# Edge features split block by block in rings of three, and second-layer loads issued a block or more ahead

**Profiler page.** The page is one execution under the profiler, slowest core; times in us unless marked ns, Lnnn a source line. Parts: engine busy times, 40 slices in busy tenths (PEclk is TensorE's granted clock), DMA queues, the critical chain, the costliest instruction groups (busy, mean ns, idle before and its releaser), DMA issues.

```text
span 866.9 us, 21216 instructions
## 1 busy us (share of the span) xinstructions
PE 729.8 (84%) x5172; PEld 433.4 (50%) x5173; DVE 733.1 (85%) x1672; ACT 680.4 (78%) x1141; POOL 30.3 (3%) x55
## 2 busy tenths in 40 slices
PE   4699999999999999933397899888898888998885
PEld 4465555555555555523254555455454544554552
DVE  6999999999999999875497877778696977887895
ACT  4499999999999999614487877778786877877782
POOL 2400000000000000103000000000000000000001
PEclk9999999999999999967599999899998999998999
DMA  4666766676677667416546555465646555454744
GB/s 124 202 208 233 247 229 230 235 242 233 223 242 241 227 225 242 128 30 179 140 114 179 148 156 146 130 163 146 171 128 178 154 153 154 136 161 128 185 122 143
DMA packets 97835, 152.88 MB, mean 176 GB/s; under 512 B 21016, under 2 KB 86749, under 8 KB 97810
## 3 DMA queue, kind: packets, MB, share of 16 engines
q1 hardware_dynamic: 95730, 146.92, 55.9%
q0 software_dynamic: 1840, 5.63, 2.2%
q10 hardware_dynamic: 240, 0.04, 0.0%
HBM read 93.33 MB, written 48.64 MB: 164 GB/s over the span
## 4 chain that ended last, share of the span: by engine, by line
PE 31%; DMA 9%; SPq 9%; issue 5%; DVE 5%; ACT 3%; ACTq 0%; DVEq 0%
PE ps L1318 24%; DMA hoh<-one_hots_kept 8%; PE ps L1307 5%; SPq L500 3%; SPq L511 2%; ACT habs L738 2%; PE ps L1380 1%; DVE vst L1147 1%; DVE yq L1151 1%; SPq L524 1%; SPq L522 1%; DMA message_parts<-reg 1%; SPq L518 1%; SPq L539 1%; SPq L532 0%
## 5 line engine op out<-in xcount | busy, mean ns | idle before, releaser
L1318 PE MATMUL ps<-hoh,vst 125*128 125x392 f16 x3300 | 597.1, 337 | 69.8 <-DMA hoh<-one_hots_kept 51.4
L1318 PEld LDWEIGHTS ps<-hoh,vst 125*128 125x128 f16 x3300 | 314.9, 100 | 322.1 <-DMA hoh<-one_hots_kept 60.3
L738 ACT ACTIVATE habs<-iota_hi,nodes 125x392 f32<-125x392 f16 x594 | 344.7, 637 | 3.0 <-DVE nodes L1036 2.3
L748 ACT ACTIVATE hoh<-habs 125x784 f16<-125x784 f32 (+1 forms) x330 | 264.3, 802 | 23.5 <-PE ps L1318 23.5
L1048 DVE TENSOR_SCALAR hoh<-iota_hi,nodes 125x392 f16<-125x392 f16 x726 | 195.6, 315 | 0.0
L1054 DVE TENSOR_TENSOR vst<-gparts,nodes 125x1280 f16<-125x1280 f16 x165 | 134.9, 818 | 0.0
L1054 DVE TENSOR_TENSOR vst<-mpart,nodes 125x1280 f16<-125x1280 f16 x165 | 134.9, 817 | 0.0
L1182 DVE TENSOR_TENSOR reg<-ps,reg 125x960 f32<-125x960 f32 x66 | 65.3, 989 | 76.3 <-ACT reg L761 74.7
L1307 PE MATMUL ps<-ywin,est 59*128 x825 | 75.9, 223 | 27.9 <-issue 27.8
L761 ACT COPY reg<-ps 125x960 f32<-125x960 f32 x66 | 53.7, 813 | 45.6 <-PE ps L1307 45.3
L1307 PEld LDWEIGHTS ps<-ywin,est 59*128 59x128 f16 x825 | 57.7, 94 | 57.6 <-issue 49.9
(11 more groups left out here) (181 smaller groups left out, 275.8 us busy)
## 6 DMA issues: line engine op xcount, KB each, us to landing
one_hots_kept<-hoh SPq DMA_DIRECT2D x165, 196.0 KB, 3.9
hoh<-one_hots_kept SPq DMA_DIRECT2D x165, 196.0 KB, 5.2
reg<-dst_scratch SPq DMA_DIRECT2D x35, 781.2 KB, 4.1
est<-eparts SPq DMA_DIRECT2D x105, 97.7 KB, 3.3
nodes<-nodes_kept SPq DMA_DIRECT2D x35, 212.5 KB, 3.4
raw<-in_edge_dram SPq DMA_DIRECT2D x36, 195.3 KB, 4.0
nodes_kept<-nodes SPq DMA_DIRECT2D x33, 212.5 KB, 4.3
efr<-in_edge_dram SPq DMA_DIRECT2D x35, 195.3 KB
```

The lines of the kernel that those rows point to most:

```text
L738: ins = nc.scalar.activation(habs[:, c, a, :], iota_hi[:], ACT.Abs, bias=hi8[:, i, t:t + 1], scale=-1.0)
L748: nc.scalar.activation(hoh[:, k, first:first + m, :], habs[:, c, 0:m, :], ACT.Relu, bias=1.0, scale=-1.0).then_inc(z.hoh_act, 1)
L1318: ins = nc.tensor.matmul(acc, vst[:, k, a, g, :], hoh[:, k, a, :], start=False, stop=False, skip_group_check=True)
```

**Starting point.**

| what | value |
|---|---|
| time, median of 3 (lowest to highest) | 870.74 us (868.21 to 872.77) |
| the profiled execution: its time, its span | 868.6 us, 866.9 us |
| busy: PE, DVE, ACT (share of the span) | 729.8 (84%), 733.1 (85%), 680.4 (78%) us |
| chain that ended last: PE L1318, DMA hoh<-one_hots_kept | 24%, 8% of the span |
| feature split: ACT L754 / DVE L1062, mean of one, x12 each, one for three blocks | 1853 / 2167 ns |
| load of two kept one-hot tiles, issue to landing, x165 | 5.2 us |

**Task.**

```python
# 3125 nodes x 16, 103125 edges (src, dst), 16 features an edge
def layer0(x, row, col):            # W_tp [16,16,16], weight [16,16], bias [16]
    messages = einsum('eu,ev,uvw->ew', x[row], x[col], W_tp)
    return zeros.at[row].add(messages) @ weight.T + bias
def layer1(x, edge, dst, src):      # kernel [16,256], bias [256]
    bond_mats = (edge_attr @ kernel + bias).reshape(E, 16, 16)
    msgs = einsum('eij,ej->ei', bond_mats, x[dst])
    return segment_sum(msgs, src, 3125)
x = layernorm(x + layer0(...))
x = layernorm(x + layer1(...))
```

**Modification.** The feature ring `raw`, the split and its semaphores go by single blocks instead of three blocks at once. SyncE's order in a block becomes: nodes for two blocks ahead, then the kept one-hots of the next block, chunk by chunk, each when the chunk of this block that holds the buffer has been scattered; after chunk 0 the masks and table three blocks ahead, after chunk 1 the split features three blocks ahead, after chunk 2 the raw features six blocks ahead. Before, a block issued masks and table two blocks ahead and then the kept one-hots of its own block. `kb` (weights used between the layers) moves to the other end of the one-hot tile, so that block 0's kept one-hots can be loaded before the second layer begins.

```diff
@@ -219,7 +219,7 @@
                 .rearrange("p (i l j) -> p i l j", i=C + 1, l=LO))
         kt = sb("kt", [128, C + 1, C], F32)
         kp = sb("kp", [128, 2, C + 1, C], F16)
-        kb = hflat[:, 0:2 * (C + 1) * LO * C].rearrange("p (k q l i) -> p k q l i", k=2, q=C + 1, l=LO)
+        kb = hflat[:, NK * CM * HI - 2 * (C + 1) * LO * C:].rearrange("p (k q l i) -> p k q l i", k=2, q=C + 1, l=LO)
         xt = sb("xt", [128, 2, A, NP], F16)
         mx = sb("mx", [128, 2], F32)
@@ -295,7 +295,7 @@
                 else:
                     self.tab_ready, self.tab_out, self.offs_in = sem("tab_ready"), sem("tab_out"), sem("offs_in")
                     self.mask_made, self.mask_out, self.mask_in = sem("mask_made"), sem("mask_out"), slots("mask_in")
-                    self.raw_in, self.e_high, self.e_low = sem("raw_in"), sem("e_high"), sem("e_low")
+                    self.raw_in, self.e_high, self.e_low = slots("raw_in"), sem("e_high"), sem("e_low")
                     self.edge_in, self.nodes_in = slots("edge_in"), slots("nodes_in")
                     self.kept_in = [sem(f"kept_in_{k}") for k in range(NK)]
                     self.p_ready, self.half_ready = sem("p_ready"), sem("half_ready")
@@ -492,20 +492,19 @@
                 sp.dma_start(ywin[3 * C + 2:NR, i, 0:WP, :], ywin[3 * C + 2:NR, 0, 0:WP, :]).then_inc(s_pats, 16)
             sp.wait_ge(s_ypad, 16)
-            def load_raw(j, u):
+            def load_raw(b, v, i):
                 z = L[1]
-                sp.wait_ge(z.e_low, u + 1)
-                sp.sem_inc(s_sp_waits, 1)
-                for i in range(U):
-                    sp.dma_start(raw[:, i, :],
-                                 edge_T.rearrange("c (b k n) -> b c k n", b=NB, k=FK)[bass.ds(j * U + i, 1), :, :, :]
-                                 .rearrange("o c k n -> (o c) k n")).then_inc(z.raw_in, 16)
-            def load_edges(n, i, v):
+                if v is not None:
+                    sp.wait_ge(z.e_low, v - 2)
+                    sp.sem_inc(s_sp_waits, 1)
+                sp.dma_start(raw[:, i, :], edge_T.rearrange("c (b k n) -> b c k n", b=NB, k=FK)[bass.ds(b, 1), :, :, :]
+                             .rearrange("o c k n -> (o c) k n")).then_inc(z.raw_in[i], 16)
+            def load_edges(v, i):
                 z = L[1]
-                sp.wait_ge(z.p_ready, n * NG + NG)
-                sp.sem_inc(s_sp_waits, 1)
-                sp.wait_ge(z.e_low, v + 2)
+                sp.wait_ge(z.p_ready, v * NG + NG)
+                sp.sem_inc(s_sp_waits, 1)
+                sp.wait_ge(z.e_low, v + 1)
                 sp.sem_inc(s_sp_waits, 1)
                 for at, part in ((0, 0), (C, 0), (2 * C + 2, 1)):
                     sp.dma_start(est[at:at + C, i, 0:BE].rearrange("c (k n) -> c k n", k=FK), eparts[:, part, i, :]
@@ -546,25 +545,35 @@
                 sp.sem_inc(s_sp_waits, 1)
                 sp.wait_ge(z.mask_out, r * 144 + 144)
                 sp.sem_inc(s_sp_waits, 1)
-                for i in range(2):
+                for i in range(U):
                     load_masks(i, r * NB + i, i)
+                sp.wait_ge(s_ytabh, (C // 2 + 1) * 16)
+                sp.wait_ge(s_ytabl, (C // 2 + 1) * 16)
+                for i in range(U):
                     load_table(i, i)
-            def step1(b, n, u, i, j, left):
-                z = L[1]
-                if i == 0:
-                    load_edges(n + 2, 2, u)
-                    load_raw(j + 1 if left >= U else 0, u + 1)
-                if i == 2:
-                    load_edges(n + 2, 1, u + 1)
-                if left >= 2:
-                    load_masks(b + 2, n + 2, (i + 2) % U)
-                    load_table(b + 2, (i + 2) % U)
+            def step1(b, n, i, left):
+                load_nodes(b + 2 if left >= 2 else 1 - left, n + 2, (i + 2) % U)
                 for k in range(NK):
-                    load_kept(b, n, k)
-                if i == 1:
-                    load_edges(n + 2, 0, u + 1)
-                load_nodes(b + 2 if left >= 2 else 1 - left, n + 2, (i + 2) % U)
+                    load_kept(b + 1 if left >= 1 else 0, n + 1, k)
+                    if k == 0 and left >= 3:
+                        load_masks(b + 3, n + 3, i)
+                        load_table(b + 3, i)
+                    if k == 1:
+                        load_edges(n + 3, i)
+                    if k == 2:
+                        load_raw(b + 6 if left >= 6 else 5 - left, n + 6, i)
+            def each_block1(r):
+                with sp.Fori(0, NJ - 2) as j:
+                    for i in range(U):
+                        step1(j * U + i, r * NB + j * U + i, i, NB)
+                for b in range((NJ - 2) * U, NB):
+                    step1(b, r * NB + b, b % U, NB - 1 - b)
             def move_offsets(count):
                 z = L[1]
@@ -581,12 +590,17 @@
                 sp.sem_inc(s_sp_waits, 1)
                 move_offsets(r + 2)
-            load_raw(0, 0)
+            for i in range(U):
+                load_raw(i, None, i)
             for i in range(2):
                 load_nodes(i, i, i)
             move_offsets(1)
-            for i in range(2):
-                load_edges(i, i, 0)
+            for i in range(U):
+                load_edges(i, i)
+                load_raw(U + i, U + i, i)
+            for k in range(2):
+                load_kept(0, 0, k)
             sp.wait_ge(s_yz, 1)
             for u in range(C // 2 + 1):
@@ -594,19 +608,27 @@
                 sp.wait_ge(s_yh, u + 1)
                 sp.dma_start(bass.AP(ytab_d.tensor, row * NTP * C, [[POS * C, NP], [NTP * C, rows], [1, POS * C]]),
                              ytab[:, row:row + rows, :, :].rearrange("p k n c -> p k (n c)")).then_inc(s_ytabh, 16)
+            sp.wait_ge(s_yp, C // 2 + 1)
+            for k in range(2, NK):
+                load_kept(0, 0, k)
             sp.wait_ge(s_ones, U * 16)
             sp.wait_ge(s_pats, 32)
-            sp.wait_ge(s_ytabh, (C // 2 + 1) * 16)
-            sp.wait_ge(s_ytabl, (C // 2 + 1) * 16)
             sp.wait_ge(s_ready1, 1)
-            over_passes(sp, L[1], first1, step1, last1)
             cnt = passes(sp, L[1])
-            sp.wait_ge(L[1].raw_in, cnt * (NJ * 48) + 48)
-            sp.sem_inc(s_sp_waits, 1)
+            with sp.Fori(0, cnt) as r:
+                first1(r)
+                each_block1(r)
+                last1(r)
...
@@ -748,10 +770,10 @@
                 nc.scalar.activation(hoh[:, k, first:first + m, :], habs[:, c, 0:m, :], ACT.Relu, bias=1.0, scale=-1.0
                                      ).then_inc(z.hoh_act, 1)
-            def split_high(v):
+            def split_high(u, i):
                 z = L[1]
-                act.wait_ge(z.raw_in, v * 48 + 48)
-                nc.scalar.activation(eparts[:, 0, :, :], raw[:], ACT.Copy, scale=escf[0:FP, 0:1]).then_inc(z.e_high, 1)
+                act.wait_ge(z.raw_in[i], u * 16 + 16)
+                nc.scalar.activation(eparts[:, 0, i, :], raw[:, i, :], ACT.Copy, scale=escf[0:FP, 0:1]).then_inc(z.e_high, 1)
             def copy_half(q, g):
                 z, m = L[1], len(GROUP_TILES[g])
@@ -809,7 +831,8 @@
             ins.then_inc(s_kb, 1)
             act.wait_ge(s_esc, 1)
             act.wait_ge(L[1].mask_out, 144)
-            split_high(0)
+            for i in range(U):
+                split_high(0, i)
             act.wait_ge(s_var, 1)
             nc.scalar.sqrt(st[:, 2, :], st[:, 1, :]).then_inc(s_std, 1)
             act.wait_ge(s_xt, A)
@@ -838,11 +861,12 @@
                     if k == 0:
                         highs(n, q + 1, 1)
-                    if i == 0 and k == 1:
-                        for e in range(U):
-                            act.wait_ge(L[1].edge_in[e], u * 48 + 48)
+                    if k == 1:
+                        u1, i1 = (u + 1 if i == U - 1 else u), (i + 1) % U
+                        act.wait_ge(L[1].edge_in[i1], u1 * 48 + 48)
                         act.sem_inc(s_act_waits, 1)
-                        split_high(u + 1)
+                        split_high(u1 + 1, i1)
                     if k == 2 and left:
                         copy_half(q + 2, 0)
                     if k == 3 and left:
@@ -851,6 +875,8 @@
                         copy_half(q + 3, 1)
             act.wait_ge(s_ready1, 1)
+            act.wait_ge(L[1].edge_in[0], 48)
+            split_high(1, 0)
             over_passes(act, L[1], first1, step1)
             act.wait_ge(L[1].acc_ready, 1)
             nc.scalar.activation(accs[:], acc, ACT.Copy, scale=outs[:, 0:1]).then_inc(s_accs, 1)
@@ -864,7 +890,6 @@
             dve.sem_inc(L[0].mask_ready, U)
             dve.sem_inc(L[0].woh_ready, U)
             dve.sem_inc(L[0].e_max, U)
-            dve.sem_inc(L[1].e_low, 1)
             for z in L:
                 dve.sem_inc(z.v_ready, CR)
             for s in (L[1].min4_ready, L[1].min2_ready, L[1].msg_ready, L[1].ml_ready):
@@ -1056,10 +1081,10 @@
```

(73 more changed lines are left out.)

**Outcome.** Change in run time: -5.7%.

The kernel after takes 817.91 us (median of 4, 815.37 to 821.30), beside 871.75 us for the kernel before on the same chip (868.21 to 873.57). The ratio is 0.943, 95% interval 0.938 to 0.947: 54 us less. The profiled execution spans 813.4 us, against 866.9 us.

The account below looks back on a forecast made before the run. The prediction took TensorE and its waits for late kept one-hots to bound the second layer: 11.8 instead of 13.3 us a block, 1.5 x 33 = 50 us less, the turn zero; 870.7 - 50 = 821 us, range 803 to 848.

Parts of the forecast that it names:

- TensorE and its waits for kept one-hots bound the layer: Second layer, 410 to 850 us: TensorE busy 370 of 440 us, 50.3 of its 70 idle us in 21 kept waits.
- A wait costs twice, by itself and by the clock after it: Second layer, TensorE: of 50 us less, some 40 are waits and the rest clock, the granted clock being 0.93.
- ScalarE and VectorE would be next, at 11.8 us a block: Second layer: ScalarE's busy time plus waits for VectorE's messages, 11.4 us a block, limits the gain; estimate 11.8 us a block.
- The extra fixed cost of the small splits: ScalarE, second layer: splitting features by single blocks adds fixed cost, perhaps 0.2 us a block.
- The turn between the layers at zero: Between the layers: first kept wait lost, three raw and three feature loads gained ahead of the table's stores; put at zero.
- SyncE's in-order queue as the way to lose: SyncE, second layer: late scatters delay table and features, 0.5 us more a block, 887 us; slower by over 0.5%: chance 0.05.

**Why the prediction was right, and where it was not.**

The forecast was 821 us (803 to 848); 817.9 us was measured.

**Main cause.** In the kernel before, TensorE waited 51.4 us in the second layer for kept one-hots, because SyncE issued a block's first kept load behind up to 8.7 us of other loads (last kept load issued at 613.9 us, next at 622.6 us) and the load then took 5.2 us (median) to land, together more than the block of 11 us that it had to hide in. The change removes that queue from the path, by loading features block by block and by issuing kept loads a block ahead: the kept waits fell to 4.6 us in 12 waits, TensorE's idle time in the layer fell by 44.0 us and its busy time by 6.0 us. Only moving the raw loads out of that queue, in the kernel before, halved the kept waits and gave 11 us.

**TensorE and its waits for kept one-hots bound the layer: right.** ScalarE's waits for VectorE's messages stayed (45.5 to 42.1 us), and the kernel was 54 us faster.

**A wait costs twice, by itself and by the clock after it: right in kind, off in its parts.** The forecast had some 40 us of waits and 10 us of clock. Measured were 44.0 us of idle time; the scatter matmuls took 17.6 us less (597.1 to 579.5 us) while the granted clock rose from 0.95 to 0.99; and the edge matmuls took 9.3 us more, which the forecast did not have. Nor is the clock a price on each wait. Of the 22 kept waits of the kernel before, 7 were followed by slow matmuls, and at two of these (431 and 654 us) the clock was low before the wait began. Of the eight stretches at the low level after the layer's start, three began in the ten scatter matmuls ahead of a kept wait (those ten took 3.12, 2.85 and 3.43 us instead of 1.82 us). By the Trainium skill, TensorE: Matmul & The Clock Gate, section What's actually happening, the throttled clock is the default and activity releases it. This trace agrees: the clock was at its low level (0.50) from 420 to 431 us, before the layer's first scatter; after a wait of 2.28 us 20 matmuls took 5.17 us instead of 3.49 us; and the next 20, behind work without a gap, took 3.49 us again. With features split by single blocks under the old order of loads, waits of 1.3 us on average left a clock of 0.99.

**ScalarE and VectorE would be next, at 11.8 us a block: the step that failed.** The 11.8 us were ScalarE's busy time and its wait for messages (11.4 us), 0.2 us for smaller splits and 0.2 us without a reason given. But TensorE itself is next: in 80 us of the middle it is busy 79.7 us, VectorE 75.5 us, ScalarE 71.9 us. The 33 blocks went from (856.90 - 431.18) / 33 = 12.9 us to (803.47 - 428.44) / 33 = 11.4 us each. The forecast's 13.3 and 11.8 us both carry the start of the layer, so its difference of 1.5 us a block came out right by luck, not because the limit was the right one. ScalarE's wait for messages does not hold TensorE back (with 42.1 us of it left, TensorE waits 5.1 us for VectorE's masked messages), so adding it to ScalarE's busy time as a bound was wrong. The extra fixed cost of the small splits was sized well (ScalarE's splits 22.2 to 29.6 us in all, 0.2 us a block) and cost no time that shows.

**The turn between the layers at zero: nearly.** Edge matmuls start at the same time (419.0 against 419.4 us); the first scattered chunk is 2.7 us sooner, since its kept one-hots are there.

**SyncE's in-order queue as the way to lose: not what happened, but closer than the forecast had it.** Late scatters delaying table and features were priced at 0.5 us a block, 887 us. With masks and table put back to two blocks ahead at the head of a block, and all else of the change kept, the kernel took 979.4 us: the table's issue stood behind the wait for a scatter that itself stood behind the table's matmuls, a ring of 16.7 us a block on average. With only the kept loads a block ahead (behind the features of one block in three) and nothing else of the change, it took 1103.9 us. Without the third block of lead for masks and table, kept loads a block ahead cost far more than they give.

**The split by single blocks was counted only as a cost.** It is worth as much as the new order of loads: either without the other gave 33 to 35 us, both together 54 us. With it, and masks, table and kept loads in their old places, the kernel took 831.3 us (0.963 of before): kept waits fell only from 51.4 to 34.4 us, but TensorE was also busy 17.5 us less. With the new order and features still split in threes it took 866.7 us (1.001). There ScalarE waited 42.6 us for the last load out of the shared split buffer to land; issuing that one load at the head of its block brought 835.1 us (0.963). By the Trainium skill, PSUM — Partial Sum Buffer, section Engine vs sequencer instructions, ScalarE's and VectorE's queues are strictly first in, first out. The trace agrees: behind one of those waits, of 4.53 us, ScalarE did none of the one-hot work that stood later in its program, VectorE then waited 5.65 us for ScalarE, and TensorE 3.03 us for VectorE.

Left open: why the edge matmuls take longer in the kernel after (ten take 0.73 us in the kernel before, in blocks with and without a kept wait, and mostly 1.2 us after); why a split in threes still costs 17 us more than one by single blocks; and how much of the single blocks' gain is their evenness and how much the longer lead of the features that came with it.

**What to carry to other kernels.**

A queue that issues in order makes its waits part of every load behind them: before moving a load ahead, follow which engine instruction ends its wait, and whether that instruction itself needs a load that stands behind it in the queue. Such a ring cost some 161 us here (979.4 against 817.9 us), from moving masks and table back by one block. A load's lead has to cover the issue time of all that stands ahead of it plus its landing, and uneven bunches use up that lead: loading features block by block, with more lead, gave 35 us with the kept loads in their old place. An engine's busy time plus its waits is not a bound on the kernel; look for the engine that fills the stretches that have no stall.

**What the runs showed of the hardware that was not expected.**

- The length of a wait alone does not tell whether TensorE's clock falls. In the kernel before, the 20 matmuls after a kept wait took 5.15 us or more in 7 of 22 cases and 3.49 us in nearly all others. Waits of 2.28 us (615 us) and 2.35 us (496 us) were followed by slow ones, waits of 3.56 us (707 us) and 3.83 us (827 us) by matmuls at full clock.
- The clock can fall without a long wait. Between 651 and 653 us the granted clock was 0.50, while TensorE ran ten scatter matmuls; only then came a kept wait of 1.19 us. The ten took 2.85 us, where they take 1.82 us at full clock, and ahead of them TensorE had idled only 0.73 us, before the edge matmuls:

```profile
648.44 1.87 PE L1307 MATMUL ps<-ywin,est 59*128 x15 [0.73 <-issue]
650.32 2.85 PE L1318 MATMUL ps<-hoh,vst 125*128 125x392 f16 x10
654.35 5.15 PE L1318 MATMUL ps<-hoh,vst 125*128 125x392 f16 x20 [1.19 <-DMA hoh<-one_hots_kept]
```

- With masks and table put back to two blocks ahead, the pair of table loads (143 and 68 KB) released its matmuls 7.8 to 8.9 us after its issue in 22 cases, while kept loads of 196 KB landed in 5.4 us (median) there. The landing of the table loads is not recorded by itself. The smaller loads were not the quicker ones here.
